# Node stages of a four-layer graph network taken bank by bank in PSUM, with batch norm on transposed nodes

**Profiler page.** One profiled execution on the slowest core, in us unless ns is written; L12 is line 12 of the kernel. 1 busy time (PEld: TensorE's weight loads), 2 busy tenths in 40 slices (PEclk: granted clock), 3 DMA queues, 4 the chain that ended last, 5 costly groups with the idle time before them and its releaser, 6 DMA issues. The chain is left out here.

```text
span 7421.5 us, 94690 instructions
## 1 busy us (share of the span) xinstructions
PE 4030.0 (54%) x24306; PEld 3495.6 (47%) x24307; DVE 3680.2 (50%) x8497; ACT 1023.7 (14%) x2073; POOL 4615.4 (62%) x4812
## 2 busy tenths in 40 slices
PE   1035854666658788587777833333633333555555
PEld 0023544555558577466676632323423333445554
DVE  8999886666668577734444322212322222323323
ACT  1000001222225433211111100000100000111111
POOL 4777776777750100067777477777477776677774
PEclk6555555666669799766666766666766666778778
DMA  2000003333357000121122311211311221222221
GB/s 71 10 2 2 2 4 81 104 109 105 106 135 238 21 0 0 39 90 52 52 52 52 103 52 52 52 52 52 105 52 52 52 52 48 69 57 57 55 57 45
DMA packets 422480, 443.50 MB, mean 60 GB/s; under 512 B 314091, under 2 KB 330052, under 8 KB 422144
## 3 DMA queue, kind: packets, MB, share of 16 engines
q0 software_dynamic: 152688, 264.85, 13.9%
q1 hardware_dynamic: 260756, 124.60, 6.2%
q10 hardware_dynamic: 8928, 52.83, 1.9%
HBM read 339.89 MB, written 108.40 MB: 60 GB/s over the span
## 5 line engine op out<-in xcount | busy, mean ns | idle before, releaser
L2052 POOL DMA_INDIRECT Y_rows<-scratch_Y,rel_rows x2352 | 2255.3, 959 | 914.7 <-issue 715.9
L2209 PE MATMUL acc<-Y_rows,onehot 128*128 x5040 | 983.4, 383 | 1407.5 <-SPq L1996 1295.5
L2209 PEld LDWEIGHTS acc<-Y_rows,onehot 128*128 128x128 f32 x5040 | 949.1, 294 | 1435.4 <-issue 1435.4
L2103 DVE TENSOR_SCALAR onehot<-col,loc,edge_weight 128x128 f32<-128x128 f32 x2520 | 667.6, 366 | 1485.9 <-PE acc L2209 1485.8
L2356 POOL DMA_INDIRECT T_rows<-scratch_T,dir_rows x784 | 756.1, 964 | 304.0 <-issue 246.1
L1384 POOL DMA_INDIRECT Q_rows<-scratch_Q,rows x806 | 764.2, 948 | 267.2 <-issue 225.6
L931 POOL DMA_INDIRECT scratch_rec<-scatter_recs,scatter_rows x782 | 773.1, 989 | 250.3 <-issue 231.4
L1536 PE MATMUL psum_h<-PN,onehotT 128*128 x1612 | 522.7, 465 | 404.8 <-ACT attr_termsT L1491 212.4
L1536 PEld LDWEIGHTS psum_h<-PN,onehotT 128*128 128x128 f32 x1612 | 424.0, 322 | 469.1 <-issue 432.2
L2465 PE MATMUL acc<-w1e_wide,attrT 112*128 112x128 f32 x1568 | 300.6, 348 | 363.9 <-DVE messages L2381 334.0
L2381 DVE TENSOR_TENSOR messages<-acc,T_rows 128x512 f32<-128x512 f32 x224 | 140.0, 625 | 627.8 <-DMA T_rows<-scratch_T,dir_rows 315.3
(11 more groups left out here) (478 smaller groups left out, 6639.1 us busy)
## 6 DMA issues: line engine op xcount, KB each, us to landing
scratch_c<-c_gamma ACTq DMA_DIRECT2D x62, 832.0 KB
c_in<-scratch_c SPq DMA_DIRECT2D x62, 832.0 KB, 4.5
scratch_Y<-Y_window SPq DMA_DIRECT2D x75, 512.0 KB, 2.6
Y_rows<-scratch_Y,rel_rows POOLq DMA_INDIRECT x2352, 2.5
slots<-scratch_rec SPq DMA_DIRECT2D x806, 2.0 KB
Q_rows<-scratch_Q,rows POOLq DMA_INDIRECT x806
T_rows<-scratch_T,dir_rows POOLq DMA_INDIRECT x784
scratch_rec<-scatter_recs,scatter_rows POOLq DMA_INDIRECT x782
```

Of the source, the lines that this page charges most:

```text
L2052: nc.gpsimd.indirect_dma_start(rows[:, to, :], None, table, bass.IndirectOffsetOnAxis(ap=K["rel_rows"][:, t:t + 1], axis=0))\
L2103: made = nc.vector.tensor_scalar(oh[:, h, u, :], K["col"][:, 0:P], loc[:, t], K["weight"][:, t], ALU.is_equal, ALU.mult)
L2209: added = nc.tensor.matmul(ps[:, ds(win[u], P)], oh[:, h, u, :], rows_f[:, ds(at[u], F)], start=False, stop=True, skip_group_check=True)
```

**Old kernel.**

| | before |
|---|---|
| time, median of 3 | 7426.22 us (7425.49 to 7426.62) |
| profiled execution | 7423.22 us, span 7421.5 us |
| TensorE busy | 4030.0 us, 54% |
| VectorE busy | 3680.2 us, 50% |
| ScalarE busy | 1023.7 us, 14% |
| GpSimd busy | 4615.4 us, 62% |
| mean granted TensorE clock | 0.679 |

**Computes.**

```python
def _L0_gnn_ref(...):          # h: the edges' hidden values after batch norm
    msgs = relu(h) @ W2 + b2
    sums = segment_sum(msgs, row, n_nodes)
    counts = segment_sum(ones, row, n_nodes)
    return sums / (counts + 1.0)[:, None] + x

def _L1_gnn_ref(...):
    deg = segment_sum(ones_like(dst), dst, N)        # loops included
    norm = rsqrt(deg)[src] * rsqrt(deg)[dst]
    h = x @ W.T
    agg = segment_sum(h[src] * norm[:, None], dst, N) + b
    r = relu(agg)
    mean, var = mean(r, axis=0), mean((r - mean) ** 2, axis=0)
    return (r - mean) * rsqrt(var + 1e-5) * gamma + beta

x = _layernorm(x + _L0_gnn_ref(x, ...), axis=-1)
x = _layernorm(x + _L1_gnn_ref(x, ...), axis=-1)
```

**Change tried.** In the edge sum, VectorE prepares each node's own share, X (2 deg + 2) + deg (beta W2 + b2), one window in each of the first 25 bodies; ScalarE shifts the pair locations inside its loop, one tile in each of 11 bodies; the factors 1/(deg + 1) and dinv are made there too. In layer 0's node stage TensorE adds sums W2 and the own share in PSUM, VectorE takes `bn_stats` of each window, the norm is one operation for each window on VectorE or ScalarE, and the nodes are transposed and multiplied with the next weight a bank at a time. The GCN stage adds H itself into its accumulator by 25 matmuls with the identity, and loads layer 2's weights. In layer 1's node stage the sums are scaled, transposed so that features stand on the partitions, batch norm is done there on one `bn_stats` for each bank, and TensorE turns the result back and adds X in PSUM; after the norm the nodes are transposed for layer 2, which begins without transposing them. Long diff, cut; `layer_norm` and the code that the new code replaces go away.

```diff
+BANKS = [(c, min(c + 512, ACC)) for c in range(0, ACC, 512)]
+ACT_BANKS, DVE_BANKS = (0, 1, 4, 5), (2, 3, 6)
+NORM_ACT, NORM_DVE = (0, 2, 4), (1, 3, 5, 6)
...
+def node_stats(nc, v, step, S, window, six, st, n, own=None, banks=None):
+    for i in range(len(BANKS)):
+        if banks is not None:
+            v.wait_ge(banks.sem, banks.n + i + 1)
+        for w in windows_of(i):
+            last = nc.vector.bn_stats(six[:, w, :], window(w))
...
+            def own_share(i):
+                step.n = n0 + 2 * i
+                w = ds(i, 1)
+                step(nc.vector.tensor_scalar(X[:, w, :], X[:, w, :], own[:, w], None, ALU.mult))
+                step(nc.vector.scalar_tensor_tensor(X[:, w, :], bank.unsqueeze(1), K["out_deg"][:, w], X[:, w, :],
+                                                    ALU.mult, ALU.add))
+            step = Chain(v, S["vector_steps"])
+            v.wait_ge(S["weights_in"].sem, S["weights_in"].n)
+            nc.vector.tensor_scalar(spread[:, :], K["ones"][:, :], K["beta_col"][:, 0:1], None, ALU.mult)\
+                .then_inc(S["shift_spread"].sem, 1)
+            step(nc.vector.tensor_scalar(own[:, :], K["out_deg"][:, :], 2.0, 2.0, ALU.mult, ALU.add))
+            n0 = step.n
...
+            both(batch, 0)
+            v.wait_ge(S["shift_made"].sem, 1)
+            own_share(0)
+            with v.Fori(1, NW) as i:
+                both(batch, i)
+                own_share(i)
+            with v.Fori(NW, bodies) as i:
+                both(batch, i)
+            step.n = n0 + 2 * NW
...
+            with act.Fori(PAIR_BODY, PAIR_BODY + PC) as i:
+                both(batch, i)
+                j = ds(i - PAIR_BODY, 1)
+                for k in range(2):
                     nc.scalar.activation(K["pair_locs"][:, k, j, :], tiles[:, j, :, k], ACT.Identity,
...
+                                         bias=K["pair_base"][:, k, j])
+            with act.Fori(PAIR_BODY + PC, bodies) as i:
+                both(batch, i)
+            root(nc, act, S, K["dinv"][:, 0:NW], 0)
...
+            nc.tensor.matmul(bank, spread[:, :], K["W2_0"][:, :], start=True, stop=False)
+            nc.tensor.matmul(bank, K["ones"][0:1, :], K["b2_row"][:, :], start=False, stop=True).then_inc(S["shift_made"].sem, 1)
...
+            for i in ACT_BANKS:
+                c, e = BANKS[i]
+                nc.scalar.activation(ST[:, c:e], ps[:, c:e], ACT.Copy, scale=K["one"][:, 0:1]).then_inc(S["bank_out"].sem, 1)
+            for i in range(4):
+                locs_back(i)
+            root(nc, act, S, st[:, 2, :], 0)
+            locs_back(4)
+            need(act, S["norm_ready"], 1)
+            for i in NORM_ACT:
+                for w in windows_of(i):
+                    last = nc.scalar.activation(X[:, w, :], ps[:, w * F:(w + 1) * F], ACT.Identity, scale=st[:, 2, w:w + 1],
+                                                bias=st[:, 3, w:w + 1])
+                last.then_inc(S["normed"].sem, 1)
+            for i, (c, e) in enumerate(BANKS):
+                need(act, S["x_turned"], i + 1)
+                nc.scalar.activation(ST[:, c:e], ps[:, c:e], ACT.Copy).then_inc(S["x_back"].sem, 1)
+            locs_back(5)
+            for i in NORM_ACT:
+                need(act, S["p_made"], i + 1)
+                for w in windows_of(i):
+                    nc.scalar.activation(H[:, w, :], ps[:, w * F:(w + 1) * F], ACT.Identity, scale=K["dinv"][:, w:w + 1])
...
+            def product(i):
+                need(pe, S["x_back"], i + 1)
+                for w in windows_of(i):
+                    last = nc.tensor.matmul(ps[:, w * F:(w + 1) * F], ST[:, w * P:(w + 1) * P], K["W_l1T"][:, :],
+                                            start=True, stop=True)
+                last.then_inc(S["p_made"].sem, 1)
+            turn_locs(0)
+            for i in range(nb):
+                need_bank(pe, S, i, ACT_BANKS, "bank_out", "bank_out_v")
+                for w in windows_of(i):
+                    to = ps[:, w * F:(w + 1) * F]
+                    nc.tensor.matmul(to, ST[:, w * P:(w + 1) * P], K["W2_0"][:, :], start=True, stop=False)
+                    last = nc.tensor.matmul(to, K["ident"][:, :], X[:, w, :], start=False, stop=True)
+                last.then_inc(S["bank_summed"].sem, 1)
+                if i == 3:
+                    turn_locs(1)
+            for i in range(2, 5):
+                turn_locs(i)
+            for i in range(nb):
+                need_bank(pe, S, i, NORM_ACT, "normed", "normed_v")
+                for w in windows_of(i):
+                    last = nc.tensor.transpose(ps[:, w * P:(w + 1) * P], X[:, w, :], K["ident"][:, :])
+                last.then_inc(S["x_turned"].sem, 1)
+                if i:
+                    product(i - 1)
+            turn_locs(5)
+            product(nb - 1)
...
+            for i in DVE_BANKS:
+                c, e = BANKS[i]
+                nc.vector.tensor_scalar(ST[:, c:e], ps[:, c:e], K["one"][:, 0:1], None, ALU.mult).then_inc(S["bank_out_v"].sem, 1)
+            scale, shift = node_stats(nc, v, step, S, lambda w: ps[:, w * F:(w + 1) * F], six, st, 0, own=K["rdeg"][:, :],
+                                      banks=S["bank_summed"])
+            need(v, S["norm_ready"], 1)
+            for i in NORM_DVE:
+                for w in windows_of(i):
+                    last = nc.vector.tensor_scalar(X[:, w, :], ps[:, w * F:(w + 1) * F], scale[:, w:w + 1], shift[:, w:w + 1],
+                                                   ALU.mult, ALU.add)
+                last.then_inc(S["normed_v"].sem, 1)
+            for i in NORM_DVE:
+                need(v, S["p_made"], i + 1)
+                for w in windows_of(i):
+                    nc.vector.tensor_scalar(H[:, w, :], ps[:, w * F:(w + 1) * F], K["dinv"][:, w:w + 1], None, ALU.mult)
...
+            for w in range(NW):
+                nc.tensor.matmul(acc[:, w * F:(w + 1) * F], K["ident"][:, :], K["H"][:, w, :], start=False, stop=True,
+                                 skip_group_check=True)
...
+            for i in DVE_BANKS:
+                for w in windows_of(i):
+                    last = nc.vector.tensor_scalar(U[:, w * F:(w + 1) * F], ps[:, w * F:(w + 1) * F], K["dinv"][:, w:w + 1], None,
+                                                   ALU.mult)
+                last.then_inc(S["bank_out_v"].sem, 1)
+            for i, (c, e) in enumerate(BANKS):
+                need(v, S["x_back"], i + 1)
+                last = nc.vector.bn_stats(groups[:, i, :], VT[:, c:min(e, N)])
+            step(last)
+            by_group = groups[:, :, :].rearrange("p b (h k) -> p (b h) k", k=3)
+            count, means, apart = (by_group[:, :, k] for k in range(3))
+            step(nc.vector.tensor_tensor(part[:, :], count, means, ALU.mult))
+            step(nc.vector.tensor_reduce(mean, part[:, :], AX.X, ALU.add))
+            step(nc.vector.tensor_scalar(mean, mean, 1.0 / N, None, ALU.mult))
+            step(nc.vector.tensor_scalar(part[:, :], means, mean, None, ALU.subtract))
+            step(nc.vector.tensor_tensor(part[:, :], part[:, :], part[:, :], ALU.mult))
+            step(nc.vector.tensor_tensor(part[:, :], part[:, :], count, ALU.mult))
+            step(nc.vector.tensor_tensor(part[:, :], part[:, :], apart, ALU.add))
+            step(nc.vector.tensor_reduce(var, part[:, :], AX.X, ALU.add))
+            nc.vector.tensor_scalar(var, var, 1.0 / N, EPS, ALU.mult, ALU.add).then_inc(S["var_made"].sem, 1)
+            need(v, S["root_made"], 1)
+            step(nc.vector.reciprocal(var, var))
+            step(nc.vector.tensor_tensor(factor, var, gamma, ALU.mult))
+            step(nc.vector.scalar_tensor_tensor(shift, mean, -1.0, factor, ALU.mult, ALU.mult))
+            nc.vector.tensor_tensor(shift, shift, beta, ALU.add).then_inc(S["bn_ready"].sem, 1)
+            v.wait_ge(S["bn_ready"].sem, 1)
+            for i in DVE_BANKS:
+                c, e = BANKS[i]
+                nc.vector.tensor_scalar(VT[:, c:e], VT[:, c:e], factor, shift, ALU.mult, ALU.add).then_inc(S["z_made_v"].sem, 1)
+            scale, off = node_stats(nc, v, step, S, lambda w: ps[:, w * F:(w + 1) * F], six, st, 1, banks=S["bank_summed"])
+            need(v, S["norm_ready"], 1)
+            for i in NORM_DVE:
+                for w in windows_of(i):
+                    last = nc.vector.tensor_scalar(X[:, w, :], ps[:, w * F:(w + 1) * F], scale[:, w:w + 1], off[:, w:w + 1],
+                                                   ALU.mult, ALU.add)
+                last.then_inc(S["normed_v"].sem, 1)
...
+            turn_ids(0)
+            for i in range(nb):
+                need_bank(pe, S, i, ACT_BANKS, "bank_out", "bank_out_v")
+                for w in windows_of(i):
+                    last = nc.tensor.transpose(ps[:, w * P:(w + 1) * P], U[:, w * F:(w + 1) * F], K["ident"][:, :])
+                last.then_inc(S["x_turned"].sem, 1)
+            for i in range(1, 4):
+                turn_ids(i)
```

(165 more changed lines are left out.)

154 lines of the change are left out of this document (38 added, 116 removed).

**Forecast.** Stages in sequence end in barriers, so one that VectorE sets lengthens the kernel one for one. Savings 49 + 40 less 5 and 3, about 81, were put at 87 us: 7,339 us, range 7,314 to 7,364.

**After the run.** Faster: a run takes 1.2% less time than it did.

The changed kernel takes 7338.15 us (median of 4, 7335.37 to 7343.07) against 7426.42 us: 88.3 us less, a ratio of 0.9881 with a 95% interval of 0.9864 to 0.9898. The profiled execution took 7337.76 us, its span is 7336.1 us, 85.4 us shorter than that of before.

What follows compares the result with a forecast made beforehand.

Steps and rivals of the forecast that it cites:

- Both are mostly VectorE passes: Node stages of layers 0 and 1, 88 and 84.5 us: mostly VectorE passes over all 3,200 columns, one behind the other.
- copies 2: Layer 0's new node stage: copies of the sums take 2 us of its estimated 39 us.
- the banks overlap more than a plain sum has it: Whole kernel: banks overlap beyond the plain sum, so the net gain was put at 87 us instead of about 81.
- Its two stages, 39 and 44 us: New node stages summed from pieces: layer 0 takes 39 us, 49 less; layer 1 takes 44 us, 40 less.
- a cold float32 matmul takes about 0.34 us, so 50 take 15 to 17 us: Products in each node stage: 50 matmuls set its first half, entered as 16 us per stage.
- Transposes, copies back, second product and scaling 12: Layer 0's new node stage, after the norm: these steps take 12 us of its estimated 39 us.
- VectorE waits up to 3.0 us for a load, so perhaps 3 of 16 us show: Edge sum: two small VectorE operations per body, 16 us in all; perhaps 0 to 6 us show, 3 in the sum.
- 25 matmuls that put H into the sums, 5 us: Ahead of the GCN's loop: 25 added matmuls give back 5 us.
- The way to a slower kernel, a GCN stage at half clock: A third of the GCN's 441 us matmul work at half clock adds 147 us, near 7,486 us; chance of slower 0.02.
- stage change and first copies 4: End of layer 1's new node stage: stage change and first copies take 4 us of its estimated 44 us.
- 25 take 7 us: Node stages' statistics: a window's take 0.28 us, so 25 take 7 us and hide behind the products.

**Why the prediction was right in its sum and wrong in several steps.**

Main cause. The two node stages became short: 88.2 to 35.3 us in layer 0 and 84.5 to 41.0 us in layer 1, 96.4 us together. 11.0 us net were given back elsewhere, nearly all in the edge sum (6.6 us) and the GCN stage (4.0 us), and the span lost 85.4 us. The stretch behind them, 4290 us, did not change. The kernel took 7338.15 us; 7,339 were forecast. Two things made the stages short: fewer VectorE passes over all 3,200 columns (VectorE's busy time in the two stages fell from 106.5 to 40.1 us), and in layer 0, by 22.8 us, products that are handed over a bank at a time and no longer a window at a time.

Layer 1 was in the main what the prediction said, VectorE passes over all 3,200 columns: VectorE was busy 70.95 of 84.5 us, and is busy 22.60 of 41.0 us now. This is read from the traces; the batch norm on transposed nodes was not tried by itself. A pass took 3.49 us, the two strided sums over windows 5.50 us each. The Trainium skill, page "VectorE: DVE Perf Modes", section "The TRN2 errata — SBUF-src ops pay a fixed extra latency per instruction", gives a float32 `tensor_tensor` of N elements as (N + 151) / 0.96 ns, which is an estimate of 3.49 us for N = 3,200; the trace agrees (3.49 us). The two sums of the batch norm, which are gone with its passes:

```profile
3064.97 5.50 DVE L1872 TENSOR_REDUCE part_sums<-ACC 128x128 f32<-128x3200 f32 x1
3070.52 0.50 PEld L1905 LDWEIGHTS node_psum<-part_sums,ones 128*128 128x128 f32 x2 [17.61 <-DVE part_sums L1872]
...
3082.26 5.50 DVE L1879 TENSOR_REDUCE part_sums<-node_work 128x128 f32<-128x3200 f32 x1
```

In their place stand seven statistics of 512 columns on features:

```profile
3010.58 3.77 DVE L1947 BATCH_NORM_STATS2 feature_six<-V_T 128x6 f32<-128x512 f32 x7 [2.40 <-ACT V_T L2037]
```

With features on the partitions the mean, the variance and the factor are numbers of a partition, so that the normalising is one operation of a bank on either engine.

"Both are mostly VectorE passes" failed for layer 0. There VectorE was busy 35.5 of 88.2 us. With the two products made a bank at a time in the kernel before, instead of one window after another, that stage became 22.8 us shorter: 22.8 of its 52.9 us were the round trips of single windows between TensorE and ScalarE, with TensorE's lower clock in them. Another 9.7 us were the stage's head. The first product came 10.7 us after the edge sum's last matmul (2420.0 to 2430.76), and comes 1.0 us after it now (2427.6 to 2428.62). In the kernel before the copies of the sums had to end first, and then W2 and beta were loaded:

```profile
2422.68 1.62 ACT L1628 ACTIVATE ST<-acc,one 128x1664 f32<-128x1664 f32 x1
2424.54 0.34 SPq L1677 DMA_DIRECT2D W<-in_L_gnn_W  x1
...
2429.72 0.29 DVE L1721 TENSOR_SCALAR shift_all<-ones,shift 128x128 f32<-128x128 f32 x1 [7.85 <-DMA shift<-in_L_gnn_beta]
```

About 4.5 us of the head were copies and 5.2 us the loads; that part was read from the traces and not tried by itself. What is left of the 52.9, about 20 us, is near the 18.0 us by which VectorE's busy time fell (35.52 to 17.48 us), but it is a remainder and was not measured either. The prediction had "copies 2" and no term for the loads; it got them for nothing, since it summed the new stage from its pieces and subtracted.

For the most part the shortness comes neither from the statistics instruction of the layer norm nor from the overlap. With `bn_stats` put into the kernel before in place of three of the layer norm's five passes, each stage lost 4.4 us and the kernel 6.9 us. (The seven `bn_stats` of the batch norm were not tried apart from the transposing.) With every step of the changed node stages made to wait for all banks of the step ahead, the stages took 49.1 and 56.1 us and the kernel 7367.8 us: 28.9 of the 96.4 us hang on the overlap.

The 6 us that the prediction took off its plain sum for "the banks overlap more than a plain sum has it" came out right by luck. Its two stages, 39 and 44 us, were 3.7 and 3.0 us too long, 6.7 us, but nearly all of that is the products: 32 us in its sum, 11.9 and 14.4 us in the trace.

Those 32 us rested on a misread row: "a cold float32 matmul takes about 0.34 us, so 50 take 15 to 17 us". The row has 1.37 us for four matmuls, and a float32 product of one window counts as two there, so 0.34 us is half a product. Products one behind the other, in layer 1 after the change, at first and a little later (start us, us):

```profile
3020.05 0.63 PE L2003 MATMUL acc<-X,ident 128*128 128x128 f32 x2
3020.48 0.64 PE L2002 MATMUL acc<-ident,V_T 128*128 128x128 f32 x2
...
3024.26 0.39 PE L2002 MATMUL acc<-ident,V_T 128*128 128x128 f32 x2
3024.48 0.39 PE L2003 MATMUL acc<-X,ident 128*128 128x128 f32 x2
```

A product follows every 0.43 us while the granted clock is 0.50 (up to 3023.3), and every 0.22 us behind it, where the mean is 0.98. By these rows 50 products take, as an estimate, 21 us at the lower clock, 1.2 GHz, and 11 us at the higher, 2.4 GHz. The forecast's 16 us stands for neither.

It also had the wrong clock for layer 0. The windows view of its products after, and of the two loops of round trips before (the clock is the number behind GpSimd's):

```profile
2428.60:2440.30 11.70, 11.68 (x104) 11.68 (x105) 5.65 (x25) 2.78 (x5) 0.00 (x0) 1.00 0.04 2
```

```profile
2430.70:2452.00 21.30, 17.35 (x55) 12.91 (x54) 4.43 (x5) 11.89 (x51) 0.00 (x0) 0.50 0.00 0
2482.00:2507.00 25.00, 23.20 (x77) 17.45 (x78) 0.00 (x0) 19.05 (x77) 0.00 (x0) 0.50 0.00 0
```

The products took 11.9 us at a granted clock of 1.00; they follow the edge sum's matmuls within about 1 us. Before, TensorE stood for 10 us ahead of them and ran at 0.50. The kernel before with its products made a bank at a time has the same idle time ahead, 9.91 us, and there the first 4.8 us of products ran at a mean of 0.53 and the last 3.1 us at 1.00. The Trainium skill, page "Advanced Engine Details and Errata", section "Clock Domains", says that the array's clock is gated to 1.2 GHz when it is idle; the trace agrees (0.50 behind the idle stretch, 1.00 without it), but in the loops of round trips the clock stayed at 0.50 although TensorE was busy 17.35 of 21.30 us. In layer 1, where TensorE idles while VectorE combines the statistics, the first nine products ran at 0.50 and the rest at the higher clock, 14.4 us in all (3019.5 to 3033.9).

"Transposes, copies back, second product and scaling 12" took 14.5, from 2448.4 to 2462.9.

"VectorE waits up to 3.0 us for a load, so perhaps 3 of 16 us show" rested on the wrong wait. Loads ended VectorE's idle time twice from 2200 to 2420 us; what it had to spare was the wait for TensorE's sums, about 1 us a body. The 16 us of work were right (VectorE's busy time in the edge sum rose by 15.1 us), but 12.2 us of idle time behind the second operation came on top: in each of 25 bodies 1.3 us lay between the last maximum and the next one-hot, and the 1 us of idle time took up most of it. The edge sum grew by 6.6 us; with the own share left out the kernel took 7329.3 us, 8.9 us less, and the edge sum 232.0 us, 8.1 us less.

"25 matmuls that put H into the sums, 5 us" was near: they took 7.3 us and the GCN stage grew by 4.0 us; what hid the rest was not tried.

```profile
2467.67 7.27 PE L1914 MATMUL acc<-H,ident 128*128 128x128 f32 x50
```

The way to a slower kernel, a GCN stage at half clock, did not come: its granted clock is 0.99 in both traces.

The early load of layer 2's weights was in the prediction only as "stage change and first copies 4", which took 5.3 us with the transposes' end. With these loads put back to the start of layer 2 the kernel took 7346.4 us, 8.3 us more, and the first product came 7.1 us later behind the first copy, so they are worth 7 to 8 us of layer 1's 43.5.

**What to carry to other kernels.**

Ask of a stage not which engine's work it looks like but which engine is busy in it: at 35 of 88 us the passes could not be the whole reason, and the loop that hands single windows between TensorE and ScalarE was worth as much. An estimate that builds the new stage from its pieces and subtracts it from the measured old one survives a wrong idea of the old one, but it says nothing of which part of the change is worth having. Before a row is divided by its count, see what one count is. Before work is put into a loop's idle time, see what that idle time waits for; a wait for the engine that bounds the loop is only as long as that engine leaves it.

**What the runs showed of the hardware beyond the forecast.**

Operations of VectorE that don't wait for each other follow faster than one lasts: a `bn_stats` of 128 columns lasts 0.28 us, but 25 in a row took 5.04 us from PSUM, 0.20 us each, and 4.93 us from SBUF. The prediction's "25 take 7 us" was 2 us too long for that reason.

TensorE's clock can come up while it runs nothing but transposes. Here are the 25 ahead of layer 2, with 9.91 us of idle time before them, in the changed kernel when each step of a node stage waits for all seven banks of the step ahead:

```profile
3066.00:3068.00 2.00, 1.97 (x10) 2.00 (x11) 0.00 (x0) 0.00 (x0) 0.00 (x0) 0.50 0.00 0
3068.00:3070.30 2.30, 2.26 (x17) 2.02 (x15) 0.00 (x0) 0.00 (x0) 0.00 (x0) 0.84 0.00 0
```

And in the kernel before, with 31.74 us of idle time before them:

```profile
3120.40:3124.60 4.20, 4.20 (x25) 3.98 (x25) 0.00 (x0) 0.00 (x0) 1.51 (x1) 0.68 0.62 179
```

The granted clock went from 0.50 to a mean of 0.84 in the one, and had a mean of 0.68 in the other. In the changed kernel the same 25 stayed at 0.50 for all of their 5.6 us. Why it rose in two kernels and not in the third is open.
